# A sparse graph layer on one core: gathers that skip empty lanes, and a rearranged end

## The chip, the cores and the metric

The kernel runs on one core of a Trainium2 chip. The metric is the device time of one execution in microseconds (us). Times are medians over runs on the same chip; the profile is of one more execution.

## The reference, cut to what matters

```python
A = adj + jnp.eye(N)                          # N = 4096, adj has entries 0 and 1, about 0.05% are 1
deg = A.sum(axis=1)
dinv = jnp.where(deg > 0, jax.lax.rsqrt(deg), 0.0)
A = A * dinv[:, None] * dinv[None, :]
R = x[:2048] @ weightr                        # 256 channels in and out
D = x[2048:] @ weightd
h = jnp.concatenate([R, D], axis=0)
out = A @ h + bias
x = _layernorm(x + leaky_relu(out, 0.01), axis=-1)   # over 256 channels, eps 1e-5
```

The matrix of the run has 8341 entries, and no row has more than 6 in one segment of columns.

## The kernel before, in words

The 4096 rows are 32 tiles of 128 rows (`t`, or `R` where a tile's output is meant). The columns are cut into three segments `s` of 1280, 1408 and 1408. The kernel reads the whole matrix once (67 MB) and treats it as sparse from there on.

**The stream** (`for t in range(TILES)`). SyncE loads a tile of the matrix into one of three buffers `raw` when ScalarE has summed and VectorE has searched the tile three before (L217 to L221). ScalarE sums a tile's rows (L283). VectorE finds up to 8 column numbers per row and segment (L495). After every four tiles a list batch turns these numbers into lanes: for each tile and segment up to 128 lanes, each with the number of a source row (`lane_idx`, L533) and the tile's row that it belongs to (`lane_row`, L526); PE helps with three small matmuls (`starts_batch`, `steps_batch`, `lanes_batch`). A lane without an entry has the number of a row of zeros, which stands behind the rows of each table. GpSimd makes `dinv` of two tiles at a time (L451, L453). PE makes the rows of x times weights (`make_rows`), ScalarE scales them by `dinv` (L267), keeps them in `acc` and stores them to tables in DRAM, one for each segment (`store_rows`, L273).

**The products.** GpSimd issues an indirect DMA that fetches 128 rows of 1 KB for a tile and segment into a slot of `ring` (`gather`, L442); with 36 slots it waits until the slot's last rows were used. VectorE builds a 128x128 matrix that is 1 where a lane belongs to a row (`build`, L544, 16 slots). PE adds up in PSUM: the tile's own `acc` through a unit matrix (L362), and for each segment this matrix times the gathered rows (L367); that is one stage (`add_rows`). Where segments are not yet there, ScalarE copies the partial sum back to `acc` (L295) and a later stage goes on from it. `make_plan` sets the order: up to four gathers a tile in the stream (56 in all, 48 stages), the rest, 40 gathers and 32 stages, in a list `late` that runs after the stream. Segment 2 of every tile is in `late`, and for tiles 28 to 31 all three segments.

**The end.** Its unit is a pair of tiles `k`, 16 in all. On VectorE: builds for the next pair, a step that multiplies PSUM by `dinv` and adds the bias (L603, one for each tile), the leaky step (L608), plus x (L611), statistics (L613, L616). In groups of two pairs, VectorE adds eps (L639), GpSimd raises to the power -1/2 (`finish`, L460), VectorE makes the shift (`shift`, L625), ScalarE makes the output (L303), and SyncE stores it (L249). Each engine works through its program in order. GpSimd's `finish` steps stand between its late gathers: one behind the gather that comes 10 after its group's last.

## Time and profile before

| | |
|---|---|
| median of 3 runs | 313.09 us (312.21 to 317.19) |
| profiled execution, its own time | 312.76 us |
| span of its profile | 311.3 us |
| mean granted TensorE clock | 0.802 |
| busy: VectorE, GpSimd | 250.2 us (80%), 123.7 us (40%) |
| busy: ScalarE, PE | 170.0 us (55%), 167.6 us (54%) |

The span runs from the first to the last instruction of the profile. Engines work side by side, so busy times don't add up to it. Times within a profile count from the start of the span.

### The profile page before, as it was taken

How to read it: one execution, taken by the hardware profiler on the slowest of the kernel's cores; microseconds unless marked ns; L12 is line 12 of the kernel's file. 1: busy time of each engine (PE TensorE's matmuls, PEld its weight loads, DVE VectorE, ACT ScalarE, POOL GpSimd, SP SyncE). 2: the span in 40 equal slices, each digit the busy share in tenths (PEclk: the TensorE clock that was granted, in tenths of full speed). 3: DMA queues.
4: the chain of work that ended last, by engine and by line, in shares of the span. 5: the costliest groups of instructions: out<-in, count | busy, mean ns of one | idle time of the engine just before them, and what ended most of it. 6: DMA issues, size and time to landing. Idle time of an engine off the chain costs nothing.

```text
span 311.3 us, 2893 instructions
## 1 busy us (share of the span) xinstructions
PE 167.6 (54%) x658; PEld 128.0 (41%) x658; DVE 250.2 (80%) x547; ACT 170.0 (55%) x193; POOL 123.7 (40%) x157
## 2 busy tenths in 40 slices
PE   1524632633629745375197886965647568556400
PEld 0413422422428544264175665743445356334200
DVE  1798499899899999789979989985019799999920
ACT  2468858868856689579656878782000222222230
POOL 5010110110527306105267756657777776551200
PEclk9999967567558995695687997978758899997855
DMA  7999999999999999999999999999533453342240
GB/s 230 414 414 424 413 416 418 412 418 408 411 410 410 403 416 416 397 421 417 393 421 400 401 409 397 406 362 356 176 108 104 115 166 97 118 136 67 67 135 5
DMA packets 36473, 97.35 MB, mean 313 GB/s; under 512 B 4067, under 2 KB 21094, under 8 KB 36454
## 3 DMA queue, kind: packets, MB, share of 16 engines
q1 hardware_dynamic: 27238, 80.36, 65.5%
q0 software_dynamic: 4608, 12.59, 12.5%
q10 hardware_dynamic: 4608, 4.20, 3.9%
q8 instruction: 6, 0.10, 0.1%
q14 instruction: 13, 0.11, 0.1%
HBM read 88.74 MB, written 8.39 MB: 312 GB/s over the span
## 4 chain that ended last, share of the span: by engine, by line
DMA 33%; DVE 27%; issue 16%; POOL 7%; ACT 5%; PE 5%; SPq 2%; ACTq 1%; DVEq 0%; POOLq 0%
DMA s_raw<-in_adj_dram 32%; DVE s_found L495 9%; POOL s_ring L442 6%; PE s_bank L328 4%; DVE s_z_bufs L603 3%; DVE s_stats L613 3%; ACT s_junk L283 3%; DVE s_z_bufs L611 3%; DVE s_z_bufs L608 3%; DVE s_spread L544 3%; SPq L220 2%; DVE s_reach L516 1%; DMA s_ring<-rows,s_lane_idx 1%; DVE s_stats L616 1%; ACTq L273 1%
## 5 line engine op out<-in xcount | busy, mean ns | idle before, releaser
L495 DVE FIND_INDEX8 s_found<-s_ones,s_raw 128x8 uint32<-128x1416 f32 (+1 forms) x96 | 150.7, 1581 | 0.0
L283 ACT ACTIVATE s_junk<-s_raw 128x4120 bf16<-128x4120 f32 x32 | 116.5, 3641 | 49.9 <-DMA s_raw<-in_adj_dram 49.9
L442 POOL DMA_INDIRECT s_ring<-rows,s_lane_idx x96 | 94.4, 984 | 31.3 <-issue 25.3
L328 PE MATMUL s_bank<-s_weights,s_x_cols 128*128 128x256 f32 x128 | 52.3, 580 | 70.8 <-ACT s_x_cols L260 47.3
L367 PE MATMUL s_bank<-s_ring,s_spread 128*128 128x256 f32 x192 | 65.9, 440 | 35.8 <-DVE s_spread L544 20.4
L328 PEld LDWEIGHTS s_bank<-s_weights,s_x_cols 128*128 128x128 f32 x128 | 36.6, 298 | 81.3 <-issue 69.0
L367 PEld LDWEIGHTS s_bank<-s_ring,s_spread 128*128 128x128 f32 x192 | 39.1, 215 | 52.2 <-DVE s_spread L544 31.7
L362 PE MATMUL s_bank<-s_acc,s_ident 128*128 128x256 f32 x160 | 54.5, 426 | 3.9 <-ACT s_acc L295 3.9
L451 POOL TENSOR_SCALAR s_deg<-s_sums 128x2 f32<-128x2 f32 x16 | 4.1, 255 | 118.7 <-ACT s_junk L283 118.7
L303 ACT ACTIVATE s_y_bufs<-s_z_bufs,s_stats 128x256 f32<-128x256 f32 x32 | 16.7, 590 | 60.1 <-DVE s_stats L625 60.1
L362 PEld LDWEIGHTS s_bank<-s_acc,s_ident 128*128 128x128 f32 x160 | 33.3, 214 | 9.5 <-ACT s_acc L295 4.4
L603 DVE SCALAR_TENSOR_TENSOR s_z_bufs<-s_bank,s_dinv,s_bias_rows 128x256 f32<-128x256 f32 x32 | 13.9, 474 | 15.9 <-PE s_bank L367 15.9
L295 ACT COPY s_acc<-s_bank 128x256 f32<-128x256 f32 x48 | 14.6, 398 | 13.0 <-PE s_bank L367 10.1
L544 DVE TENSOR_SCALAR s_spread<-s_lanes,s_lane_row 128x128 f32<-128x128 f32 x96 | 21.4, 287 | 0.0
L460 POOL TENSOR_TENSOR s_stats<-s_stats,s_half_neg 128x4 f32<-128x4 f32 (+1 forms) x9 | 8.7, 970 | 22.3 <-DVE s_stats L639 22.2
L316 PE MATMUL s_bank<-s_ident,s_x_early 128*128 128x128 f32 x64 | 13.1, 340 | 5.8 <-POOL s_lane_cells L422 5.8
L316 PEld LDWEIGHTS s_bank<-s_ident,s_x_early 128*128 128x128 f32 x64 | 10.2, 185 | 9.1 <-POOL s_lane_cells L422 5.8
L267 ACT ACTIVATE s_acc<-s_bank,s_dinv 128x256 f32<-128x256 f32 x32 | 13.2, 461 | 1.1 <-POOL s_dinv L453 1.1
L613 DVE BATCH_NORM_STATS2 s_stats<-s_z_bufs 128x6 f32<-128x256 f32 x32 | 12.0, 418 | 0.5
L510 DVE CAST s_start<-s_bank 128x12 f16<-128x12 f32 x8 | 1.3, 168 | 13.8 <-PE s_bank L336 13.8
L453 POOL TENSOR_TENSOR s_dinv<-s_deg,s_half_neg 128x2 f32<-128x2 f32 x16 | 11.8, 739 | 1.3
L260 ACT COPY s_x_cols<-s_bank 128x512 f32<-128x512 f32 x16 | 9.2, 575 | 4.7 <-PE s_bank L316 4.7
(58 smaller groups left out, 98.7 us busy)
## 6 DMA issues: line engine op xcount, KB each, us to landing
s_raw<-in_adj_dram SPq DMA_DIRECT2D x64, 704.0 KB, 12.0
s_raw<-in_adj_dram SPq DMA_DIRECT2D x32, 640.0 KB, 9.7
s_x_early<-in_x_dram SPq DMA_DIRECT2D x8, 512.0 KB, 11.1
rows<-s_acc ACTq DMA_DIRECT2D x32, 128.0 KB, 7.1
out_dram<-s_y_bufs SPq DMA_DIRECT2D x16, 256.0 KB, 2.3
s_raw<-in_x_dram SPq DMA_DIRECT2D x1, 2048.0 KB, 18.3
s_ring<-rows,s_lane_idx POOLq DMA_INDIRECT x96, 5.8
s_raw<-in_x_dram SPq DMA_DIRECT2D x1, 1536.0 KB, 15.0
```

What stands on the lines that cost most here:

```text
L283: nc.scalar.activation(junk[:, :], raw[:, t % RAW, :], ACT.Abs, accum_out=sums[:, t:t + 1]).then_inc(sum_ok, 1)
L295: nc.scalar.copy(acc[:, R, :], y_ps_of(stage)).then_inc(acc_ok, 1)
L303: i = nc.scalar.activation(y_bufs[:, k % 4, v * C:(v + 1) * C], z_bufs[:, k % 4, v * C:(v + 1) * C], ACT.Identity, bias=stat(k, 20 + v), s ...
L316: i = nc.tensor.transpose(xT_bank[:, (v * KC + k) * P:(v * KC + k + 1) * P], x_early[:, g % 2, 2 * m % BATCH + v, k * P:(k + 1) * P], iden ...
L328: i = nc.tensor.matmul(h_banks[m % 2][:, v * C:(v + 1) * C], x_cols[:, m % 2, v * KC + k, :], weights[:, side, k, :], start=(k == 0), stop ...
L362: nc.tensor.matmul(y_ps_of(k), ident[:, :], acc[:, R, :], start=True, stop=False, skip_group_check=True)
L367: i = nc.tensor.matmul(y_ps_of(k), spread[:, built_at[R, s] % S_RING, :], rows, start=False, stop=s == segs[-1], skip_group_check=True)
L442: nc.gpsimd.indirect_dma_start(rows, None, tables[s], bass.IndirectOffsetOnAxis(ap=lane_idx[:, R * NS + s:R * NS + s + 1], axis=0)).then_i ...
L495: return nc.vector.max_index(found[:, t // BATCH % 2, t % BATCH, s, :], ones[:, 0:K], seg_cols(t, s, K))
L544: nc.vector.tensor_scalar(spread[:, n_built % S_RING, :], lanes32[:, :], lane_row[:, R * NS + s:R * NS + s + 1], None, ALU.is_equal).then_ ...
L603: i = nc.vector.scalar_tensor_tensor(zk[:, v * C:(v + 1) * C], y_ps_of(N_EARLY + n), dinv[:, ENDS[n]:ENDS[n] + 1], bias_rows[:, :], ALU.mu ...
L613: i = nc.vector.bn_stats(stat(k, 6 * v, 6), zk[:, v * C:(v + 1) * C])
```

## The change

1. **Skipped lanes.** An empty lane's number is now out of the table's bounds, and the gather gets a bound (`bounds_check`) and leaves such a lane's part of the slot as it was. So the zero rows and their stores go, `ring` is cleared once at the start, and an empty lane's `lane_row` gets 256 added, so that no row claims it: in each list batch two small steps in place of one copy.
2. **Order of the end.** Tiles 0 to 27 come first in the list of ends, then 28 to 31; the late gathers begin with two of tile 28, then segment 2 of tiles 0 to 27, then what is left of 28 to 31. `ring` has 40 slots, `spread` 20, builds are made 8 stages ahead.
3. **Another form of the norm.** With `root` = deg x dinv, the sum is kept without its factor `dinv`: z = leaky(sum + root x bias) + root x x, and eps is multiplied by deg. The bias is added by PE, as a diagonal matrix of `root` (made by GpSimd, 4 slots) times the bias rows, in each tile's first stage (28 in the stream, 4 in the end).
4. **Another division of the end.** ScalarE copies a pair's sums out of PSUM into `raw` buffer 1 (8 pairs), five pairs ahead of its output steps, which write in place.

```diff
-RING = 36
-S_RING = 16
+RING = 40
+S_RING = 20
+DIAGS = 4
+Z_PAIRS = 8
+U_AHEAD = 5
+S_AHEAD = 8
...
-    ends = rest[:12] + full + rest[12:]
-    late = [(R, s) for R in full for s in todo[R // 2 * 2]] + [(R, NS - 1) for R in ends]
+    ends = rest + full
+    first = [(R, s) for R in full for s in todo[R // 2 * 2]]
+    late = first[:2] + [(R, NS - 1) for R in rest] + first[2:] + [(R, NS - 1) for R in full]
...
-                    sp.wait_ge(consts, N_CONSTS)
-                    for s in range(NS):
-                        sp.dma_start(tables[s][WIDTHS[s]:WIDTHS[s] + 1, :], zeros[:, :]).then_inc(zero_st, 16)
...
-            for k in range(TILES // 2):
+            def sums_out(k):
+                act.wait_ge(y_ps, N_EARLY + 2 * k + 2)
+                if k >= Z_PAIRS:
+                    act.wait_ge(stored[k % Z_PAIRS], 16 * (k // Z_PAIRS))
+                nc.scalar.copy(z_pair(k), y_pair(k)).then_inc(u_ok, 1)
+
+            def normal(k):
                 act.wait_ge(shift_ok, group_of[k] + 1)
...
+            for k in range(PAIRS + U_AHEAD):
+                if k < PAIRS:
+                    sums_out(k)
+                if k >= U_AHEAD:
+                    normal(k - U_AHEAD)
...
                 nc.tensor.matmul(y_ps_of(k), ident[:, :], acc[:, R, :], start=True, stop=False, skip_group_check=True)
+                if k in first_no:
+                    pe.wait_ge(diag_ok, first_no[k] + 1)
+                    nc.tensor.matmul(y_ps_of(k), diag[:, first_no[k] % DIAGS, :], bias_rows[:, :],
+                                     start=False, stop=False, skip_group_check=True)
...
+            nc.gpsimd.memset(ring[:, :, :], 0.0).then_inc(ring_ok, 1)
...
-                    bass.IndirectOffsetOnAxis(ap=lane_idx[:, R * NS + s:R * NS + s + 1], axis=0)).then_inc(landed, 16)
+                    bass.IndirectOffsetOnAxis(ap=lane_idx[:, R * NS + s:R * NS + s + 1], axis=0),
+                    bounds_check=WIDTHS[s] - 1, oob_is_err=False).then_inc(landed, 16)
+
+            def make_diag(k):
+                n = first_no[k]
+                R = stage_segs[k][0]
+                pool.wait_ge(root_ok, R // 2 + 1)
+                if n >= DIAGS:
+                    pool.wait_ge(y_ps, firsts[n - DIAGS] + 1)
+                nc.gpsimd.tensor_scalar(diag[:, n % DIAGS, :], ident[:, :], root[:, R:R + 1], None,
+                                        ALU.mult).then_inc(diag_ok, 1)
...
+                    nc.gpsimd.tensor_tensor(root[:, both], deg[:, both], dinv[:, both], ALU.mult).then_inc(root_ok, 1)
+                for _ in VISITS[t]:
+                    if seen in first_no:
+                        make_diag(seen)
...
             for n, (R, s) in enumerate(LATE):
                 gather(R, s)
+                if n >= 24 and tail_firsts:
+                    make_diag(tail_firsts.pop(0))
...
-                nc.vector.tensor_copy(lane_row[:, cells_of(j)], lane_cols[:, :, K + 2])
...
+                then(nc.vector.tensor_tensor(kk[:, :], lane_idx[:, cells_of(j)],
+                                             widths[:, :, :].rearrange("p b s -> p (b s)"), ALU.is_ge))
+                nc.vector.scalar_tensor_tensor(lane_row[:, cells_of(j)], kk[:, :], float(2 * P), lane_cols[:, :, K + 2],
+                                               ALU.mult, ALU.add).then_inc(lane_ok, 1)
...
             def ending(k):
...
-                    i = nc.vector.scalar_tensor_tensor(zk[:, v * C:(v + 1) * C], y_ps_of(N_EARLY + n),
-                                                       dinv[:, ENDS[n]:ENDS[n] + 1], bias_rows[:, :],
-                                                       ALU.mult, ALU.add)
...
+                dve.wait_ge(u_ok, k + 1)
                 then(nc.vector.scalar_tensor_tensor(zk, zk, SLOPE, zk, ALU.mult, ALU.max))
...
-                then(nc.vector.tensor_tensor(zk, zk, x_late(2 * k), ALU.add))
                 for v in range(2):
-                    i = nc.vector.bn_stats(stat(k, 6 * v, 6), zk[:, v * C:(v + 1) * C])
+                    R = ENDS[2 * k + v]
+                    i = nc.vector.scalar_tensor_tensor(z_pair(k, v, 1), x_late(2 * k + v, 1), root[:, R:R + 1],
+                                                       z_pair(k, v, 1), ALU.mult, ALU.add)
+                then(i)
+                for v in range(2):
+                    i = nc.vector.bn_stats(stat(k, 6 * v, 6), z_pair(k, v, 1))
```

How the order moves. GpSimd, from the last `dinv` of the stream to its last step, before (L442 is a gather, L460 a `finish`; the first 4 of the 26 gathers belong to the stream):

```order
L453 TENSOR_TENSOR s_dinv<-s_deg,s_half_neg 128x2
L442 DMA s_ring<-rows,s_lane_idx 128x256 x26
L460 TENSOR_TENSOR s_stats<-s_stats,s_half_neg 128x2x2
L442 DMA s_ring<-rows,s_lane_idx 128x256 x4
...
L442 DMA s_ring<-rows,s_lane_idx 128x256 x2
L460 TENSOR_TENSOR s_stats<-s_stats,s_half_neg 128x2x2 x2
L460 TENSOR_TENSOR s_stats<-s_stats,s_half_neg 128x2 x2
```

The same place now (L476 is a gather, L505 `root`, L487 a diagonal, L514 a `finish`):

```order
L498 TENSOR_TENSOR s_dinv<-s_deg,s_half_neg 128x2
L476 DMA s_ring<-rows,s_lane_idx 128x256 x4
L505 TENSOR_TENSOR s_root<-s_deg,s_dinv 128x2
L487 TENSOR_SCALAR s_diag<-s_ident,s_root 128x128 x2
L476 DMA s_ring<-rows,s_lane_idx 128x256 x16
L514 TENSOR_TENSOR s_stats<-s_stats,s_half_neg 128x2x2
L476 DMA s_ring<-rows,s_lane_idx 128x256 x4
...
L476 DMA s_ring<-rows,s_lane_idx 128x256
L487 TENSOR_SCALAR s_diag<-s_ident,s_root 128x128
...
L476 DMA s_ring<-rows,s_lane_idx 128x256 x4
L514 TENSOR_TENSOR s_stats<-s_stats,s_half_neg 128x2x2
L514 TENSOR_TENSOR s_stats<-s_stats,s_half_neg 128x2 x2
```

The first `finish` has moved from behind 22 late gathers to behind 16, three small steps stand ahead of the late gathers, and four diagonals, each behind one gather, stand among the later ones.

VectorE, one pair of the end before (L544 builds, L625 `shift`):

```order
L544 TENSOR_SCALAR s_spread<-s_lanes,s_lane_row 128x128 x2
L603 SCALAR_TENSOR_TENSOR s_z_bufs<-s_bank,s_dinv,s_bias_rows 128x256 x2
L608 SCALAR_TENSOR_TENSOR s_z_bufs<-s_z_bufs 128x512
L611 TENSOR_TENSOR s_z_bufs<-s_z_bufs,s_raw 128x512
L613 BN_STATS s_stats<-s_z_bufs 128x6 x2
L616 BN_AGGR s_stats<-s_stats 128x2 x2
L625 SCALAR_TENSOR_TENSOR s_stats<-s_stats 128x2x2
```

And now (L604 builds, L680 `shift`):

```order
L604 TENSOR_SCALAR s_spread<-s_lanes,s_lane_row 128x128 x2
L659 SCALAR_TENSOR_TENSOR s_raw<-s_raw 128x512
L664 SCALAR_TENSOR_TENSOR s_raw<-s_raw,s_root 128x256 x2
L668 BN_STATS s_stats<-s_raw 128x6 x2
L671 BN_AGGR s_stats<-s_stats 128x2 x2
L680 SCALAR_TENSOR_TENSOR s_stats<-s_stats 128x2x2
```

The two steps that read PSUM are gone from VectorE, the addition of x became two steps of half the width, and all of them read and write `raw`.

## Rows read from the trace of the kernel before

**Rows 1.** Busy time by stage: us, busy (x instructions) of each engine, PEclk, DMA.

```profile
core 0: us, PE busy (x) PEld busy (x) DVE busy (x) ACT busy (x) POOL busy (x), PEclk, DMA share, GB/s
20.00:200.00 180.00, 104.15 (x441) 82.67 (x442) 164.43 (x301) 133.69 (x138) 59.57 (x76) 0.78 1.03 411
92.00:112.00 20.00, 17.76 (x78) 14.25 (x79) 19.90 (x41) 13.78 (x15) 9.55 (x12) 0.91 1.03 409
...
212.00:232.00 20.00, 9.76 (x36) 7.12 (x37) 2.86 (x14) 1.84 (x6) 15.12 (x17) 0.67 0.65 207
232.00:300.00 68.00, 39.35 (x138) 28.20 (x136) 61.11 (x183) 16.66 (x32) 36.55 (x37) 0.88 0.38 112
300.00:311.00 11.00, 0.00 (x0) 0.00 (x0) 0.00 (x0) 0.00 (x0) 0.00 (x0) 0.50 0.12 39
```

**Rows 2.** Timeline of GpSimd: start us, us, what [idle before <-releaser].

```profile
216.42 0.95 POOL L442 DMA_INDIRECT s_ring<-rows,s_lane_idx  x1 [0.30 <-issue]
...
231.52 0.95 POOL L442 DMA_INDIRECT s_ring<-rows,s_lane_idx  x1 [0.30 <-issue]
...
243.01 0.95 POOL L442 DMA_INDIRECT s_ring<-rows,s_lane_idx  x1 [0.31 <-issue]
243.99 1.04 POOL L460 TENSOR_TENSOR s_stats<-s_stats,s_half_neg 128x4 f32<-128x4 f32 x1
245.22 1.02 POOL L442 DMA_INDIRECT s_ring<-rows,s_lane_idx  x1 [0.18 <-issue]
...
267.94 1.48 POOL L442 DMA_INDIRECT s_ring<-rows,s_lane_idx  x1 [0.19 <-issue]
```

**Rows 3.** Timeline of VectorE: the end's first step, and one pair.

```profile
232.56 0.88 DVE L603 SCALAR_TENSOR_TENSOR s_z_bufs<-s_bank,s_dinv,s_bias_rows 128x256 f32<-128x256 f32 x2 [15.88 <-PE s_bank L367]
...
266.54 0.48 DVE L544 TENSOR_SCALAR s_spread<-s_lanes,s_lane_row 128x128 f32<-128x128 f32 x2
266.93 0.87 DVE L603 SCALAR_TENSOR_TENSOR s_z_bufs<-s_bank,s_dinv,s_bias_rows 128x256 f32<-128x256 f32 x2
267.83 0.69 DVE L608 SCALAR_TENSOR_TENSOR s_z_bufs<-s_z_bufs 128x512 f32<-128x512 f32 x1
268.56 0.69 DVE L611 TENSOR_TENSOR s_z_bufs<-s_z_bufs,s_raw 128x512 f32<-128x512 f32 x1
269.29 0.75 DVE L613 BATCH_NORM_STATS2 s_stats<-s_z_bufs 128x6 f32<-128x256 f32 x2
...
270.44 0.48 DVE L544 TENSOR_SCALAR s_spread<-s_lanes,s_lane_row 128x128 f32<-128x128 f32 x2
```

**Rows 4.** The chain that ended last, at the first gather of the end.

```profile
226.49 2.99 DMA s_ring<-rows,s_lane_idx
```

**Rows 5.** The same chain at its end: start us, us, what.

```profile
294.04 0.79 DVE s_z_bufs L603 x2
...
298.07 1.14 ACT s_y_bufs L303 x2
299.21 0.49 ACTq L202
```

**Rows 6.** Groups by line: xcount | busy us, mean ns | idle before.

```profile
L260 ACT COPY s_x_cols<-s_bank 128x512 f32<-128x512 f32 x16 | 9.2, 575 | 4.7 <-PE s_bank L316 4.7
L413 POOL TENSOR_SCALAR_AFFINE_SELECT s_ident<-s_ident 128x128 f32<-128x128 f32 x1 | 0.3, 293 | 0.2 <-POOL s_half_neg L411 0.2
```

**Rows 7.** Timeline of PE, a matmul being two records: in the stream, in the end.

```profile
96.30 0.60 PE L362 MATMUL s_bank<-s_acc,s_ident 128*128 128x256 f32 x2
96.73 0.59 PE L367 MATMUL s_bank<-s_ring,s_spread 128*128 128x256 f32 x2
...
230.60 1.06 PE L362 MATMUL s_bank<-s_acc,s_ident 128*128 128x256 f32 x2
231.46 1.06 PE L367 MATMUL s_bank<-s_ring,s_spread 128*128 128x256 f32 x2
```

**Rows 8.** Gathers of the whole span (ns min/median/max), and their DMA queue.

```profile
L442 POOL DMA_INDIRECT s_ring<-rows,s_lane_idx x96: 942/953/1487, 82.0 to 277.5; - x96
...
q0 software_dynamic: 4608, 12.59, 12.5%
```

**Rows 9.** Timeline of GpSimd at the start of the stream.

```profile
3.67 2.06 POOL L422 IOTA s_lane_cells<- 128x1536 f16 x1
...
21.60 0.23 POOL L451 TENSOR_SCALAR s_deg<-s_sums 128x2 f32<-128x2 f32 x1 [15.87 <-ACT s_junk L283]
```

More of the change, by code:

```diff
@@ L90, in sparse_path @@
     built_at = {g: n for n, g in enumerate(built)}
+    firsts = [k for k, m in enumerate(earlier) if m < 0]
+    first_no = {k: n for n, k in enumerate(firsts)}
     built_upto = [max(built_at[R, s] for s in segs) + 1 for R, segs in stage_segs]
-    tables = [nc.dram_tensor(f"rows{s}", [WIDTHS[s] + 1, C], f32, kind="Internal").ap() for s in range(NS)]
+    tables = [nc.dram_tensor(f"rows{s}", [WIDTHS[s], C], f32, kind="Internal").ap() for s in range(NS)]
     raw = sb("raw", [P, RAW, ROW])
@@ L130, in sparse_path @@
     marks = sb("marks", [P, 4])
-    stats = sb("stats", [P, 4, 24])
-    z_bufs = sb("z_bufs", [P, 4, 2 * C])
-    y_bufs = sb("y_bufs", [P, 4, 2 * C])
+    stats = sb("stats", [P, Z_PAIRS, 24])
+    root = sb("root", [P, TILES])
+    diag = sb("diag", [P, DIAGS, P])
     HALF_X = TILES // 2
@@ L155, in sparse_path @@
     ring_ld = [sem(f"ring_ld{k}") for k in range(RING)]
-    spread_ok, y_ps, acc_ok, z_ok = sem("spread_ok"), sem("y_ps"), sem("acc_ok"), sem("z_ok")
+    spread_ok, y_ps, acc_ok, u_ok = sem("spread_ok"), sem("y_ps"), sem("acc_ok"), sem("u_ok")
+    root_ok, diag_ok = sem("root_ok"), sem("diag_ok")
     var_ok, rstd_ok, shift_ok, y_ok = sem("var_ok"), sem("rstd_ok"), sem("shift_ok"), sem("y_ok")
-    stored = [sem(f"stored{k}") for k in range(4)]
+    stored = [sem(f"stored{k}") for k in range(Z_PAIRS)]
     link, bad_ok, bad_ps, flag_ok = sem("link"), sem("bad_ok"), sem("bad_ps"), sem("flag_ok")
-    N_CONSTS = 14
+    N_CONSTS = 13
+    PAIRS = TILES // 2
     GROUPS_END = [(2 * q, 2 * q + 1) for q in range(TILES // 4 - 1)] + [(TILES // 2 - 2,), (TILES // 2 - 1,)]
@@ L174, in stat, with z_pair @@
     def stat(k, n, m=1):
-        return stats[:, k % 4, n:n + m]
+        return stats[:, k % Z_PAIRS, n:n + m]
     def stat_group(q, n, m):
         ks = GROUPS_END[q]
-        return stats[:, ks[0] % 4:ks[0] % 4 + len(ks), n:n + m]
+        first = ks[0] % Z_PAIRS
+        return stats[:, first:first + len(ks), n:n + m]
+    def z_pair(k, v=0, m=2):
+        first = (2 * (k % Z_PAIRS) + v) * C
+        return raw[:, 1, first:first + m * C]
     def seg_cols(t, s, more=0):
@@ L249, in _ @@
                 sp.dma_start(out_v[ENDS[2 * k] // 2],
-                             y_bufs[:, k % 4, :].rearrange("p (v n) -> p v n", v=2)).then_inc(stored[k % 4], 16)
-            for k in range(4):
-                sp.wait_ge(stored[k], 16 * TILES // 8)
+                             z_pair(k).rearrange("p (v n) -> p v n", v=2)).then_inc(stored[k % Z_PAIRS], 16)
+            for k in range(Z_PAIRS):
+                sp.wait_ge(stored[k], 16 * PAIRS // Z_PAIRS)
         @block.scalar
@@ L455, in _ @@
                     gather(R, s)
+                if t % 2 == 1:
+                    m = t // 2
+                    both = slice(2 * m, 2 * m + 2)
+                    pool.wait_ge(pow_ok, m + 1)
+                    nc.gpsimd.tensor_tensor(root[:, both], deg[:, both], dinv[:, both], ALU.mult).then_inc(root_ok, 1)
+                for _ in VISITS[t]:
+                    if seen in first_no:
+                        make_diag(seen)
+                    seen += 1
             def finish(q):
@@ L585, in _ @@
             nc.vector.tensor_tensor(marks[:, 2:3], marks[:, 0:1], marks[:, 1:2], ALU.max).then_inc(bad_ok, 1)
-            dve.wait_ge(bias_ld, 16)
-            for k in range(2):
+            for k in range(S_AHEAD):
                 build(N_EARLY + k)
+            dve.wait_ge(root_ok, PAIRS)
             X_PARTS = []
@@ L638, in _ @@
                 if k == GROUPS_END[q][-1]:
-                    nc.vector.tensor_scalar(stat_group(q, 16, 2), means(q, 1), EPS, None, ALU.add).then_inc(var_ok, 1)
+                    first, m = GROUPS_END[q][0], len(GROUPS_END[q])
+                    nc.vector.scalar_tensor_tensor(
+                        stat_group(q, 16, 2),
+                        deg[:, 2 * first:2 * (first + m)].rearrange("p (k v) -> p k v", v=2), EPS, means(q, 1),
+                        ALU.mult, ALU.add).then_inc(var_ok, 1)
             while shifted < len(GROUPS_END):
```

39 lines of the change are left out of this document (18 added, 21 removed).

## The prediction

> **What bounds the kernel now.** I read the busy time by stage first. From 20 to 200 us the 16 DMA engines are full (share 1.03, 411 GB/s) and VectorE is busy for 164.4 of 180 us, so adjacency stream and VectorE are nearly level there. From 212 to 232 us every engine except GpSimd (15.1 of 20 us) is mostly idle; from 232 to 300 us VectorE is busy for 61.1 of 68 us; the last 11 us hold no work [rows 1]. The end is therefore two pieces in a row: a wait for gathers, then VectorE.
>
> GpSimd's timeline gives the first piece. The 40 late gathers begin at 216.42; from there to 231.52 it starts 13 of them, so 12 distances make 15.10 us, 1.258 us each, of which 0.95 is busy [rows 2]. The first eight are for tiles 28 to 31, so tile 0's last segment comes ninth, at 226.49, and lands 2.99 us later [rows 4]; VectorE has waited 15.88 us when its first pair starts at 232.56 [rows 3].
>
> The second piece is VectorE's program for a pair of tiles: builds 0.39 us, two bias steps from PSUM 0.90, leaky 0.73, x added 0.73, then statistics and a small step 1.15, in all 3.90 from 266.54 to 270.44 [rows 3]. Sixteen of these make 62 us. The last pair takes 5.17 us from its first step (294.04) to the end of ScalarE's last output (299.21); the span ends 12.1 us later [rows 5]. I keep these 12.1.
>
> **The change part by part: the end.** The copy out of PSUM goes to ScalarE, as one 512-wide copy of 0.575 us a pair (the row has the same shape, read from PSUM) [rows 6]. ScalarE has 16.7 us of work in 68, so 16 copies (9.2 us) fit beside it [rows 1]. VectorE loses 0.90 us a pair. The 0.73 us addition becomes two 256-wide scalar_tensor_tensor steps: halves of the 512-wide one would be 0.69 together, the PSUM form costs 0.87 for two [rows 3]; I take 0.80. A pair is then 0.39 + 0.73 + 0.80 + 1.15 = 3.07 us.
>
> GpSimd no longer has eight gathers of tiles 28 to 31 in front, only two. Before its late gathers it now has one small product (root) and two diagonal products; a 128x128 pass of GpSimd has a row of 0.293 us [rows 6], so three of them and their gaps are about 1.2 us (0.6 to 2.0). The late gathers start at 216.4 + 1.2 = 217.6. The ring of 40 makes each late gather wait for an early stage only, which PE has done by then, so no ring wait is left. VectorE's lane indices of the last batch are now later by about 0.4 us and PE's four diagonal matmuls before them by 1.7 us at 0.43 each [rows 7], which the 1.2 us on GpSimd about cover.
>
> The gathers of tiles 0 and 1 are third and fourth: the second of them starts at 217.6 + 3 x 1.26 = 221.4 and lands at 224.4, or, I allow, up to 3 us later while the x loads and row stores are still under way. With 1.5 us for PE and the copy, VectorE's first pair starts between 226 and 229; I take 227.5 instead of 232.56. At 3.07 us each VectorE alone would start its last pair at 273.6.
>
> GpSimd is then the later one. All 40 late gathers must be issued; six of the inverse-root steps stand between them, each lengthening a start-to-start distance from 1.26 to 2.21 us (243.01 to 245.22), so 0.95 [rows 2]; and four diagonals at about 0.35. The last gather starts at 217.6 + 39 x 1.26 + 6 x 0.95 + 4 x 0.35 = 273.8 against 277.5 before [rows 8]. It lands at 276.8; PE's matmul (0.43 to 0.9) and the copy (0.58) with their semaphores need 1.5, so the last pair can start at 278.3. VectorE meanwhile follows GpSimd: each shift waits in order for an inverse root that stands behind four gathers (4 x 1.26 + 0.95 = 5.99 us for two pairs, against 6.14 on VectorE), so they are level. Behind a waiting shift stand VectorE's next builds and pairs, and PE and ScalarE behind those. The pair before last ends at about 278.5, so the last one is not held longer.
>
> The last pair from there: 5.17 less the 0.79 of the two bias steps, plus 0.07 = 4.45 us [rows 5]; ScalarE ends at 278.5 + 4.45 = 283.0, and I add 0.6 because the outputs of the pairs before it, 1.14 us each, are now queued close ahead of it: 283.6. That is 15.6 us before 299.21.
>
> **The stream.** The matrix has 8341 entries over 96 gathers of 128 lanes, so 32% of the lanes are empty. The gathers' queue holds 12.5% of 16 engines' span [rows 8], 0.405 us of all engines for each. If the empty lanes' share goes, the 52 gathers inside the stream give back 52 x 0.405 x 0.32 = 6.7 us of DMA time. Bounds: 6.7 if DMA alone set the pace, 0 if VectorE does or if skipped lanes still cost their time. Against it, VectorE gets about 0.4 us in each of eight list batches (two small steps in place of a copy), 3.2 us, none of it free where VectorE is full. PE gets 28 diagonal matmuls, 12.2 us at 0.43 [rows 7], within 104 busy of 180 us [rows 1], but 12 of them stand in three successive tile steps around 92 to 112 us, where PE is busy for 17.8 of 20 us [rows 1]: I put 1 to 2 us on VectorE's wait for the list starts that PE makes behind them. GpSimd waits there for PE before it may reuse a diagonal, with the next gathers queued behind it. I take the sum as zero, with -6.7 and +5 as ends.
>
> At nothing: clearing the ring, 10240 elements a partition. GpSimd wrote 1536 half-words in 2.06 us, 1.34 ns each, so 13.7 us; it is idle for 15.87 us from there until the first row sums, which hides it [rows 9]; were it over that, the first tiles' scaling would be late by the excess. The three zero stores, the other variance step and the bias load's earlier wait are too small or too early.
>
> Sum: 311.3 - 15.6 = 295.7 of span, 1.46 us more for the run (312.76 against 311.3), 297.2; the median of the runs shown is 0.3 above the profiled one, and I add 0.5 for PE, whose matmuls in the end take 0.86 instead of 0.43 us where its granted clock is the lower one (230.60 to 231.46) [rows 7]. Forecast 298.
>
> **What a gather costs when lanes are skipped** no row shows, and forty stand in a row on the path. From below: if the 0.95 shrank with the lanes, 0.65, and the pitch 0.95; from above: the dearest gather seen, 1.487 [rows 8], which came beside VectorE's 512-wide steps [rows 2, 3], and the pitch 1.79. I take 1.26, since 942 and 953 ns are its lowest and median. The Trainium skill (DMA: Bandwidth & Descriptors, Anatomy of one DMA) says that many descriptors can be emitted before their incremental cost shows; by it the pitch stays 1.26 and the time 298, and the shrinking gather of the first rival is excluded. No run here shows it yet.
>
> **Rivals.**
> First, skipped lanes make gathers shorter on GpSimd. Then VectorE sets the end: last pair at 273.6, ScalarE's end at 273.6 + 4.45 = 278.0, another 5.6 us: 292. For it: work per lane; against it: a fixed part in 0.95 that no row separates. 18%.
>
> Second, the stream pays: VectorE's additions and PE's clusters are not hidden, and skipping gives no DMA time back: +5, so 303. For it: VectorE at 164 of 180 us. Against it: SyncE's loads are issued well ahead. 14%.
>
> Third, the other side: the check of each index makes gathers dearer, or the busier VectorE holds GpSimd up more often, towards 1.487. Each 0.1 us costs 40 x 0.1 = 4 us in the end, so 15 us are gone from +0.38 per gather; at +0.53 it is 21.2 us: 298 + 21 = 319, and the gathers of the stream's last tiles, which stand ahead of the late ones, take it to 321. 9%, and 9% for in between, 307 to 319.
>
> Fourth, the change doesn't do what it says: the gathers still cost all lanes everywhere. The end does not rest on that, so the time is the forecast's.
>
> **How the numbers follow.** The forecast with 295 to 302 has 50%, the first rival 18 (288 to 295), the second 14 (302 to 307), in between 9, the third 9. Two per cent is 6.3 us, about what a measurement can tell: faster is below 306.8, same to 319.4. Faster: 50 + 18 + 13 = 81, less 3 for the unknown gather price; same 13, slower 9. The range 288 to 309 leaves out the third rival and most of the case between.
>
> **What would show it.** Right: late gathers at a pitch near 1.26 with no ring wait; VectorE's first pair near 227.5; a pair near 3.1 us; the last gather near 274 and ScalarE's end near 284. Wrong: a gather's mean above 1.1 us or below 0.85; VectorE waiting at shifts for several us each; late gathers that begin more than 3 us after 217.6; a first row sum or `dinv` delayed by the clearing.

## The result, and the profile after

The changed kernel takes 308.45 us (median of 11 runs, 307.49 to 310.66) against 312.54 (11 runs, 312.01 to 317.19) for the one before on the same chip: ratio 0.988, 95% interval 0.985 to 0.990. That is 4.1 us gained where 15 were forecast; 308.45 lies inside the range, 10.4 us from the forecast. The profiled execution took 308.44 us, its span is 307.0.

Busy time by stage, answering to [rows 1]:

```profile
core 0: us, PE busy (x) PEld busy (x) DVE busy (x) ACT busy (x) POOL busy (x), PEclk, DMA share, GB/s
20.00:200.00 180.00, 110.16 (x475) 89.49 (x476) 169.17 (x312) 133.05 (x137) 78.94 (x112) 0.75 1.02 401
...
212.00:232.00 20.00, 14.76 (x64) 10.59 (x63) 8.48 (x35) 3.95 (x10) 15.89 (x19) 0.91 0.46 142
232.00:300.00 68.00, 39.34 (x134) 27.64 (x132) 46.41 (x152) 24.50 (x46) 45.18 (x44) 0.81 0.34 105
```

The end did what the change is for: VectorE falls from 61.1 to 46.4 of 68 us, and ScalarE rises to 24.5. The stream gained nothing: GpSimd is busy for 78.9 instead of 59.6 us there, and VectorE for 4.7 us more. DMA moves 401 instead of 411 GB/s, 1.8 MB less in these 180 us; that is about what the 52 gathers there skip (an estimate by their number: 52/96 of 4.03 MB, 2.2 MB), and its share stays full, 1.02. GpSimd's row of gathers now lasts longest, so its timeline comes next, answering to [rows 2]:

```profile
210.24 1.98 POOL L487 TENSOR_SCALAR s_diag<-s_ident,s_root 128x128 f32<-128x128 f32 x2
212.31 0.23 POOL L496 TENSOR_SCALAR s_deg<-s_sums 128x2 f32<-128x2 f32 x1
...
218.65 0.20 POOL L505 TENSOR_TENSOR s_root<-s_deg,s_dinv 128x2 f32<-128x2 f32 x1
218.82 1.24 POOL L487 TENSOR_SCALAR s_diag<-s_ident,s_root 128x128 f32<-128x128 f32 x2
220.23 1.08 POOL L476 DMA_INDIRECT s_ring<-rows,s_lane_idx  x1 [0.17 <-issue]
221.61 1.01 POOL L476 DMA_INDIRECT s_ring<-rows,s_lane_idx  x1 [0.31 <-issue]
222.93 1.01 POOL L476 DMA_INDIRECT s_ring<-rows,s_lane_idx  x1 [0.30 <-issue]
...
259.74 1.56 POOL L476 DMA_INDIRECT s_ring<-rows,s_lane_idx  x1 [0.17 <-issue]
261.35 0.62 POOL L487 TENSOR_SCALAR s_diag<-s_ident,s_root 128x128 f32<-128x128 f32 x1
262.14 1.08 POOL L476 DMA_INDIRECT s_ring<-rows,s_lane_idx  x1 [0.17 <-issue]
...
282.20 1.01 POOL L476 DMA_INDIRECT s_ring<-rows,s_lane_idx  x1 [0.30 <-issue]
```

The late gathers begin at 220.23 and the last starts at 282.20; 217.6 and 273.8 were forecast. Two gathers in a row are 1.31 us apart, and some last 1.5. The groups behind this (nanoseconds: least, median, most), with the diagonals and the gathers' queue, answering to [rows 6, 8]:

```profile
L476 POOL DMA_INDIRECT s_ring<-rows,s_lane_idx x96: 994/1006/1557, 82.2 to 282.2; - x96
...
L487 POOL TENSOR_SCALAR s_diag<-s_ident,s_root 128x128 f32<-128x128 f32 x32 | 20.6, 651 | 2.7 <-PE s_bank L401 2.3
...
q0 software_dynamic: 4608, 8.56, 9.1%
```

The queue moves 8.56 instead of 12.59 MB, 32% less, so the lanes are skipped; yet each gather holds GpSimd for 1.006 instead of 0.953 us (medians). VectorE's first pair, a wait at a `shift`, and two further pairs, answering to [rows 3]:

```profile
228.40 0.69 DVE L659 SCALAR_TENSOR_TENSOR s_raw<-s_raw 128x512 f32<-128x512 f32 x1 [6.92 <-ACT s_raw L320]
...
242.84 0.16 DVE L680 SCALAR_TENSOR_TENSOR s_stats<-s_stats 128x4 f32<-128x4 f32 x1 [4.93 <-POOL s_stats L514]
...
246.53 0.68 DVE L659 SCALAR_TENSOR_TENSOR s_raw<-s_raw 128x512 f32<-128x512 f32 x1
...
249.77 0.68 DVE L659 SCALAR_TENSOR_TENSOR s_raw<-s_raw 128x512 f32<-128x512 f32 x1
```

A pair takes 3.2 us. VectorE waits at a `shift` for 4.93 us, and once more for 2.58 (265.01), because the inverse root stands behind GpSimd's gathers. GpSimd itself never waits for VectorE between its first late gather and its last, so these waits do not lengthen its row. Next PE at the end (a matmul is two records; idle before it in brackets):

```profile
271.10 1.03 PE L401 MATMUL s_bank<-s_ring,s_spread 128*128 128x256 f32 x4
280.85 1.22 PE L401 MATMUL s_bank<-s_ring,s_spread 128*128 128x256 f32 x2 [8.72 <-DMA s_ring<-rows,s_lane_idx]
281.86 1.06 PE L392 MATMUL s_bank<-s_acc,s_ident 128*128 128x256 f32 x2
282.72 1.06 PE L395 MATMUL s_bank<-s_bias_rows,s_diag 128*128 128x256 f32 x2
283.57 2.18 PE L401 MATMUL s_bank<-s_ring,s_spread 128*128 128x256 f32 x6
285.59 0.59 PE L392 MATMUL s_bank<-s_acc,s_ident 128*128 128x256 f32 x2
286.02 0.59 PE L395 MATMUL s_bank<-s_bias_rows,s_diag 128*128 128x256 f32 x2
...
288.61 1.46 PE L401 MATMUL s_bank<-s_ring,s_spread 128*128 128x256 f32 x6
```

PE waits 8.72 us for the last segment of tile 28, whose gather is fourth from last (278.09). Behind that one matmul stand, in program order, five matmuls each for tiles 29, 30 and 31, most of whose operands have long landed. The heap runs from 280.85 to 290.10, at first with the granted clock at the lower of its levels (1.2 GHz) after the idle stretch: from tile 29's unit matmul to the next step is 0.86 us (281.86 to 282.72), from tile 30's 0.43 (285.59 to 286.02). The granted clock of the two stretches (third from last number; 1.00 is 2.4 GHz):

```profile
281.00:285.00 4.00, 4.00 (x10) 0.50 0.25 71
286.00:290.00 4.00, 4.00 (x19) 1.00 0.19 66
```

The chain that ended last goes on from there, answering to [rows 5]:

```profile
290.10 0.58 ACT s_raw L320
290.69 4.43 ACT s_raw L325 x9
295.12 0.49 ACTq L220
295.61 0.98 ACT s_raw L325 x2
```

The last pair's sums are out at 290.7. Twelve output steps of ScalarE follow (pairs 10 to 15), the last pair's own two at their end; ScalarE ends at 296.6, forecast 283.6. On its timeline:

```profile
290.58 6.00 ACT L325 ACTIVATE s_raw<-s_raw,s_stats 128x256 f32<-128x256 f32 x12
```

### The profile page after: what moved, and what is told of

Read it like the earlier page. It is cut to its first block, busy times and chain, and to the rows that moved or that the text cites. A ratio compares the mean times of both kernels' runs of the same rounds, so it can differ in the third digit from the quotient of the medians.

```text
span 307.0 us, 3181 instructions
## 1 busy us (share of the span) xinstructions
PE 178.8 (58%) x722; PEld 138.0 (45%) x722; DVE 250.3 (82%) x539; ACT 179.1 (58%) x209; POOL 163.2 (53%) x205
## 3 DMA queue, kind: packets, MB, share of 16 engines
q0 software_dynamic: 4608, 8.56, 9.1%
q10 hardware_dynamic: 4608, 4.20, 4.0%
## 4 chain that ended last, share of the span: by engine, by line
issue 21%; POOL 18%; DMA 18%; DVE 17%; PE 14%; ACT 6%; ACTq 1%; SPq 1%; POOLq 0%; DVEq 0%
DMA s_raw<-in_adj_dram 16%; POOL s_ring L476 12%; DVE s_found L552 11%; PE s_bank L356 6%; PE s_bank L401 4%; DVE s_pay L548 3%; POOL s_diag L487 3%; PE s_bank L392 2%; ACT s_junk L298 2%; DMA s_ring<-rows,s_lane_idx 2%; ACT s_raw L325 2%; POOL s_stats L514 1%; PE s_bank L395 1%; ACTq L288 1%; SPq L238 1%
## 5 line engine op out<-in xcount | busy, mean ns | idle before, releaser
L476 POOL DMA_INDIRECT s_ring<-rows,s_lane_idx x96 | 100.9, 1051 | 31.1 <-issue 25.8
L356 PE MATMUL s_bank<-s_weights,s_x_cols 128*128 128x256 f32 x128 | 50.5, 564 | 64.9 <-ACT s_x_cols L275 42.5
L401 PE MATMUL s_bank<-s_ring,s_spread 128*128 128x256 f32 x192 | 63.7, 427 | 22.6 <-DMA s_ring<-rows,s_lane_idx 21.4
L320 ACT COPY s_raw<-s_bank 128x512 f32<-128x512 f32 x16 | 9.4, 585 | 42.1 <-PE s_bank L401 42.1
L395 PE MATMUL s_bank<-s_bias_rows,s_diag 128*128 128x256 f32 x64 | 20.3, 401 | 3.4 <-POOL s_diag L487 3.4
L487 POOL TENSOR_SCALAR s_diag<-s_ident,s_root 128x128 f32<-128x128 f32 x32 | 20.6, 651 | 2.7 <-PE s_bank L401 2.3
L604 DVE TENSOR_SCALAR s_spread<-s_lanes,s_lane_row 128x128 f32<-128x128 f32 x96 | 21.8, 297 | 0.0
L659 DVE SCALAR_TENSOR_TENSOR s_raw<-s_raw 128x512 f32<-128x512 f32 x16 | 11.0, 686 | 13.0 <-ACT s_raw L320 13.0
L325 ACT ACTIVATE s_raw<-s_raw,s_stats 128x256 f32<-128x256 f32 x32 | 16.9, 594 | 3.6 <-DVE s_stats L680 3.6
L395 PEld LDWEIGHTS s_bank<-s_bias_rows,s_diag 128*128 128x128 f32 x64 | 12.7, 202 | 6.5 <-POOL s_diag L487 4.6
L664 DVE SCALAR_TENSOR_TENSOR s_raw<-s_raw,s_root 128x256 f32<-128x256 f32 x32 | 14.3, 489 | 0.6
```

The source lines that it names most:

```text
L325: i = nc.scalar.activation(z_pair(k, v, 1), z_pair(k, v, 1), ACT.Identity, bias=stat(k, 20 + v), scale=stat(k, 18 + v))
L356: i = nc.tensor.matmul(h_banks[m % 2][:, v * C:(v + 1) * C], x_cols[:, m % 2, v * KC + k, :], weights[:, side, k, :], start=(k == 0), stop ...
L395: nc.tensor.matmul(y_ps_of(k), diag[:, first_no[k] % DIAGS, :], bias_rows[:, :], start=False, stop=False, skip_group_check=True)
L401: i = nc.tensor.matmul(y_ps_of(k), spread[:, built_at[R, s] % S_RING, :], rows, start=False, stop=s == segs[-1], skip_group_check=True)
L476: nc.gpsimd.indirect_dma_start(rows, None, tables[s], bass.IndirectOffsetOnAxis(ap=lane_idx[:, R * NS + s:R * NS + s + 1], axis=0), bounds ...
L487: nc.gpsimd.tensor_scalar(diag[:, n % DIAGS, :], ident[:, :], root[:, R:R + 1], None, ALU.mult).then_inc(diag_ok, 1)
```

## The experiments

Each run was timed beside the kernel before on the same chip, but not all on one chip; the kernel before had medians of 312.4 to 312.7 us beside them. "Last row sums" is the start of ScalarE's row sums of tile 31 in the one profile of the run, a mark of how long the stream took, and "last gather" the start of that gather.

| run | us | ratio to before [95%] | last row sums | last gather |
|---|---|---|---|---|
| before | 312.5 | | 205.79 | 277.5 |
| changed | 308.45 | 0.988 [0.985, 0.990] | 207.01 | 282.2 |
| e1, before with skipping only | 316.47 | 1.011 [1.006, 1.016] | 207.04 | 282.0 |
| e17, before with the list steps only | 313.52 | 1.005 [1.002, 1.007] | 206.29 | 278.3 |
| e7, changed, zero rows, no bound | 308.11 | 0.983 [0.980, 0.986] | 209.41 | 281.6 |
| e11, e7 with the old list steps | 306.07 | 0.980 [0.977, 0.983] | 205.75 | 279.5 |
| e8, changed, nearly all lanes skipped | 302.99 | 0.969 [0.966, 0.972] | 198.20 | 277.8 |
| e2, changed, no bias | 302.06 | 0.964 [0.960, 0.968] | 207.74 | 278.2 |
| e4, diagonals by ScalarE | 305.11 | 0.975 [0.971, 0.979] | 208.32 | 278.6 |
| e13, bias at the last stage | 305.81 | 0.978 [0.977, 0.980] | 207.47 | 280.7 |
| e3, PE's order of the last stages | 305.09 | 0.975 [0.971, 0.978] | 207.79 | 283.1 |
| e9, full tiles in the middle | 307.13 | 0.982 [0.978, 0.986] | 206.82 | 281.7 |
| e12, full tiles tile by tile | 304.68 | 0.976 [0.973, 0.979] | 207.39 | 282.3 |
| e10, first version of all | 303.64 | 0.970 [0.965, 0.974] | 211.13 | 278.7 |
| e14, second | 300.89 | 0.963 [0.962, 0.965] | 205.71 | 277.9 |
| e15, third, no skipping | 298.20 | 0.955 [0.953, 0.956] | 205.79 | 275.2 |
| e16, third, with skipping | 300.25 | 0.962 [0.959, 0.965] | 206.62 | 277.8 |
| e18, changed, ring cleared by ScalarE | 309.87 | 0.994 [0.990, 0.997] | 208.57 | 282.8 |
| e19, e16, ring cleared by ScalarE | 301.75 | 0.966 [0.963, 0.968] | 208.19 | 278.7 |

### What skipping costs: e1, e17, e7, e11, e8

e1 puts part 1 of the change alone into the kernel before.

> The kernel before with the skipped lanes alone (bound on the gather, ring cleared once, the two list steps), nothing of the end moved. Theory A (the price of skipping is small and the stream gives nothing back): gathers at 1.00 us instead of 0.95, a pitch of 1.31 instead of 1.26, so 0.05 x 9 late gathers ahead of VectorE's first pair; the list steps cost up to 3 us, the lighter DMA gives back as much; 311 to 315 us. Rival B (the lighter DMA is worth its 6.7 us in the stream): 306 to 308 us. Rival C (the check makes gathers dear): a mean above 1.1 us and over 316 us.

It is 3.7 us slower than before, more than theory A allowed, without the dear gathers of rival C (their mean is 1.045 us): skipping alone is a loss. Its profile shows where most of it arises. The late gathers begin 3.1 us later than before, and the first of them waited for VectorE's last list:

```profile
219.48 1.00 POOL L438 DMA_INDIRECT s_ring<-rows,s_lane_idx  x1 [1.98 <-DVE s_lane_row L532]
```

VectorE's first pair starts 3.2 us later (235.74). e17 takes from e1 only what VectorE does for the lists:

```diff
-nc.vector.tensor_copy(lane_row[:, cells_of(j)], lane_cols[:, :, K + 2])
+then(nc.vector.tensor_tensor(kk, lane_idx[:, cells_of(j)], widths, ALU.is_ge))
+nc.vector.scalar_tensor_tensor(lane_row[:, cells_of(j)], kk, 256.0, lane_cols[:, :, K + 2], ALU.mult, ALU.add)
```

> The kernel before with the two further list steps of VectorE alone; nothing skipped, no bounds check. If they are what the stream lost (VectorE is busy 53 to 57 of each 60 us there): the last row sums start 1.2 to 3.7 us later than 205.8 and the time is 314 to 316. If the gathers' own check is: row sums at 205.8, time within 0.8 us of before, 312 to 313.3.

1.1 us, the last row sums half a microsecond later: between the two answers. So the list steps are about a third of the 3.7, by intervals that leave 0.6 to 2.2 us for them. They alone put the end of the last list at 215.76 instead of 214.82; in e1 it is at 218.71. What else holds it up there is not separated. e7 and e11 go the other way and take skipping out of the changed kernel, first the gathers' part, then the list steps too:

```diff
-bounds_check=WIDTHS[s] - 1, oob_is_err=False).then_inc(landed, 16)
+).then_inc(landed, 16)
-nc.gpsimd.memset(ring[:, :, :], 0.0).then_inc(ring_ok, 1)
```

> The changed kernel with row 1 of the change undone in the gathers alone: empty lanes gather a row of zeros again, no bounds check, no clearing of the ring; the two further list steps on VectorE stay. Theory A (a gather with a bounds check holds GpSimd about 0.05 us longer, 40 of them in a row in the second half): the gather's median returns from 1.006 to about 0.955 us, the last gather starts about 2 us earlier, time 305.5 to 307. Rival L (what skipping costs is the stream's 1.2 us, through VectorE's two further list steps, and the wait for the last list): within 0.7 us of the changed kernel's 308.4, the last tile's row sums still near 207.0. Rival B (skipping does lighten the DMA): 310 to 314.

> As the run before, and the two further list steps on VectorE are gone too, so that nothing of the skipping is left and the rest of the change stands alone. Theory A with the cost of skipping alone that e1 gave (3.7 us): about 304.7; of it the list steps give 1 to 2 us, with the last tile's row sums back near 205.8 and no wait for the last list ahead of the first late gather. If the list steps cost nothing: the same as the run before, 305.5 to 307, row sums near 207.

The gather is back at its old price in both (e7, the group of gathers):

```profile
L481 POOL DMA_INDIRECT s_ring<-rows,s_lane_idx x96: 942/953/1479, 83.6 to 281.6; - x96
```

e11 wins 2.4 us, e7 only 0.3 by its median (1.4 by its ratio): its profiled stream ended 2.4 us later than the changed kernel's, which ate the gathers' gain in that execution. Whether the skipped 4 MB relieve the stream is not settled by these: from e7 to the changed kernel the row sums come 2.4 us earlier, from e17 to e1 0.75 later, one profile each. e8 asks what a gather's time depends on:

```diff
-bounds_check=WIDTHS[s] - 1, oob_is_err=False
+bounds_check=0, oob_is_err=False
```

> The changed kernel with the bounds check set so low that nearly every lane of every gather is skipped (the neighbours' rows are left out of the sums): nothing else changes. If GpSimd's time per gather follows the lanes that it writes: the median falls well under 1.006 us (0.7 or less) and the time by 8 us or more, near 300. If it is set by 128 lanes, skipped or not: the median stays 1.00 us, the second half's gathers start where they did, and only their landing (2.7 to 3.0 us) may shorten: 306 to 308.5.

```profile
L476 POOL DMA_INDIRECT s_ring<-rows,s_lane_idx x96: 994/1006/1930, 82.9 to 277.8; - x96
...
q0 software_dynamic: 4608, 0.06, 1.0%
```

With next to nothing moved, the gather takes the same 1.006 us and as many packets: GpSimd pays for 128 lanes and, with a bound, 0.05 us on top. So far as expected. Not expected was the time, 303: the stream ended 8.8 us earlier. Taking 8.5 MB away does help; the 4 MB that the change takes away did not beat its costs. Of the 8.8 us only 4.0 reach the first late gather (216.22): the last tiles' row sums end at 201.96, but GpSimd comes to their `deg` only at 205.89, without an idle stretch before it.

### What the diagonals cost: e2, e4, e13

e2 leaves the bias out, with its diagonals and matmuls; e4 has ScalarE make them, in the stream, and GpSimd makes `root` ahead of a tile's gathers; e13 adds the bias at each tile's last stage, from diagonals that ScalarE makes after the stream.

```diff
-    firsts = [k for k, m in enumerate(earlier) if m < 0]
+    firsts = []                                                  # e2
+    firsts = list(range(N_EARLY, len(stage_segs)))               # e13
```

> The changed kernel without the bias: GpSimd makes no diagonals and PE multiplies none; the output lacks the bias. Theory A (diagonals are what the forecast undersized): late gathers begin near 217.6 instead of 220.2, the four diagonals between them (0.8 us each with their gap) go, PE has 4 matmuls fewer behind the last waits (1.7 to 3.4 us): 8 us less, 300 to 302 us. Rival B (the gathers' own price and GpSimd held up by VectorE is what was undersized): 2 to 3 us less, 305 to 307 us.

> The changed kernel; ScalarE makes the diagonals (32 slots, two a pair right after it has stored the pair's rows), GpSimd none. Theory A: GpSimd is 20.6 us lighter, its late gathers begin about 2 us earlier (the last list batch, not GpSimd, is then what they wait for, near 218.4) and end 3.2 us earlier: 5 us less, 303 to 304 us; ScalarE's 32 steps (11 us) stay hidden in the stream. Rival B (ScalarE's extra steps delay its row sums and the stream): no gain, 307 to 311 us.

> The changed kernel with the bias added at each tile's last stage instead of its first, the 32 diagonals made by ScalarE in one row after the last row sums, and sqrt(deg) ahead of the gathers on GpSimd. Theory D (the diagonals cost 5 to 6 us of GpSimd and VectorE's and ScalarE's time in the stream, as the kernel without bias showed): the last gather starts near 278.2, as without bias, the last row sums near 207.0, time 302.0 to 303.5. Rival (32 passes of 0.35 us on ScalarE, 11 us after the stream, hold up the first pairs, and 64 more products on TensorE wait for them): 304 to 307, the first pair on VectorE after 231.

Without bias 6.4 us go, 4.0 of them by an earlier last gather. Only 0.65 of these are there at the first late gather, which now waits for the last list:

```profile
219.58 1.02 POOL L476 DMA_INDIRECT s_ring<-rows,s_lane_idx  x1 [1.06 <-DVE s_lane_row L592]
```

The other 3.4 come from the row of late gathers itself, 58.6 us from the first to the last instead of 62.0. e4 gets 3.3 where 5 were expected; its first late gather starts at 219.85, and its row takes 58.75 us. In e13 the rival won: all 32 diagonals stood ahead of the first pair's sums, VectorE's first pair began at 235.41, and GpSimd then waited for VectorE's variances.

### What PE's heap costs: e3, e9, e12

e3 changes PE's program alone: for the last four stages it first does everything except the last segment. (The sums come out changed by this; the run shows the time of the order alone.)

> The changed kernel; PE does the unit, bias and first two segments' matmuls of the last four stages before it waits for any of their last segments. Theory A (16 matmuls queued behind the wait for tile 28's last segment, 9.2 us from its landing to the last sum): the last sum comes 1 us after the last gather landed, 4 us earlier: 304 to 305 us. Rival B (VectorE's pair and the outputs behind it set the end anyway): under 1.5 us less, 307 to 308.5 us.

3.4 us. e9 moves the full tiles (28 to 31, all of whose segments are in `late`) to the middle, e12 leaves them last and issues their gathers tile by tile:

```diff
-    late = first[:2] + [(R, NS - 1) for R in rest] + first[2:] + [(R, NS - 1) for R in full]
+    late = first[:2] + [(R, NS - 1) for R in rest] + [g for R in full for g in first + [(R, NS - 1)]
+                                                      if g[0] == R and g not in first[:2]]        # e12
```

> The changed kernel with tiles 28 to 31 taken up in the middle of the end (after the first 20 of the others) rather than last; the diagonals of their bias move with them. Theory P (the heap on TensorE, 16 products of stages 28 to 31 behind the wait for tile 28's last segment, costs about 4 us at the end): no heap, the last product within 2 us of the last gather's landing, 304 to 306. Rival (the heap hides behind ScalarE's own queue of the last pairs): 307.5 or more.

> The changed kernel with one line of the plan altered: the last four tiles' gathers come tile by tile (28's last segment right after its first ones) instead of all last segments at the very end. The gathers' number, their pace on GpSimd and the end of the last one stay. Theory P (the heap on TensorE behind the wait for tile 28's last segment costs 3 to 4 us): no wait over 5 us on TensorE near the end other than one per tile, the last product within 2 us of the last landing, 304 to 306. Rival (ScalarE's twelve queued outputs behind the last sums set the end, whatever TensorE does): 307 or more.

e9 came between its two answers and only moved the heap: ScalarE waited 13.1 us for sums in the middle, then six pairs came within 13 us, and VectorE needs 3.2 for each. e12's last gather starts when the changed kernel's does, and the end is 3.8 us earlier. The chain that ended last, of e12:

```profile
282.33 2.89 DMA s_ring<-rows,s_lane_idx
285.26 0.71 PE s_bank L402 x2
286.00 0.59 ACT s_raw L321
286.58 4.43 ACT s_raw L326 x9
```

From the last gather's start to the copied sums it is now 4.25 us; 4.5 was forecast, 8.5 is what the changed kernel took. What is left, ten outputs of earlier pairs queued behind the copy, is ScalarE's order.

### All together: e10, e14, e15, e16

e10 has no skipping, e4's diagonals, e9's order, and ScalarE's last sums ahead of four pairs' outputs. e14 has e13's bias and e12's order in place of e4's and e9's. e15 is e14 with 24 of the diagonals where ScalarE waits for the last early sums:

```diff
+                if t == TILES + 2:
+                    act.wait_ge(root_ok, PAIRS)
+                    for n in range(24):
+                        make_diag(n)
```

> The changed kernel without any of the skipping, its diagonals made by ScalarE, tiles 28 to 31 in the middle, and ScalarE's last three sums ahead of the steps that write earlier tiles out. If the four costs add (skipping 3.7, diagonals 3.3, heap 3, ScalarE's order about 0.8): 308.4 - 10.8, near 297.6; the last gather would start near 274.5. If they overlap in GpSimd's chain: 299 to 302.

> The changed kernel without any of the skipping, the bias and its diagonals as in the run before, the last four tiles' gathers tile by tile, and ScalarE's last sums ahead of the outputs of pairs 12 to 15. By the sum of the parts (skipping 2.4 to 3.7, diagonals 5 to 6, heap 3): 296.5 to 298.5; row sums back near 205.8, the last gather near 274, the last product near 278.5. If VectorE's 16 pairs become the bound: 16 x 3.2 us from 228 end at 279.5, so not before that; then 299 to 300.

> The run with everything (no skipping, bias at the last stage with ScalarE's diagonals, last four tiles tile by tile, ScalarE's last sums first), with 24 of the diagonals made in the stretch in which ScalarE waits for the last early sums and the other 8 beside the later pairs. Theory F (GpSimd's row of gathers and the last pair set the end, as forecast): the first pair on VectorE near 225, no wait of GpSimd for VectorE's variance, last gather near 275, 297.5 to 299.5. Rival (another limit stands behind: the last landing, TensorE at its low clock and the last pair): the last gather starts under 276.5 and the time still stays above 300.

> As the run before, with skipping: lanes without an entry skipped, bounds check, ring cleared, the two further list steps. If skipping costs 0.05 us per gather and 1 to 2 us of the stream: 3 to 4 us over the run before, 301 to 303. If its cost was particular to the plan of the changed kernel: within 1 us of it.

e10 (expected 297.6, or 299 to 302) lost its gain twice: to the middle heap, and to the stream, where ScalarE's diagonals stand; its last row sums are at 211.13, against 205.71 in e14, which has the diagonals behind the stream. e14 (expected 296.5 to 300) was held by the late first pair (232.65). e15 came as expected, at 298.20 us (297.77 to 298.51), 4.5% under the kernel before. Its chain:

```profile
275.21 3.65 DMA s_ring<-rows,s_lane_idx
278.91 1.24 PE s_bank L422 x2
280.17 0.59 ACT s_raw L334
280.79 0.70 DVE s_raw L659
281.51 0.89 DVE s_raw L664 x2
282.43 0.76 DVE s_stats L668 x2
283.69 1.64 ACT s_raw L339 x3
285.34 0.49 ACTq L223
```

That is the forecast's chain: last gather, landing, one matmul, the copy, one pair. e16, with skipping, is 2.05 us dearer, less than the 3 to 4 expected, which confirms the loss: its last gather starts 2.6 us later. Of these, 2.2 are there at the first late gather (216.99 in e15), which waits for the last list:

```profile
219.18 1.00 POOL L492 DMA_INDIRECT s_ring<-rows,s_lane_idx  x1 [1.68 <-DVE s_lane_row L591]
```

So here, as in e1, skipping costs more through the last list than through the 0.05 us of each gather.

### The clearing of the ring: e18, e19

The changed kernel's timelines of VectorE and GpSimd, near the start:

```profile
5.60 8.51 DVE L548 TENSOR_SCALAR s_pay<-s_own_lane 128x12 f16<-128x12 f32 x1 [4.33 <-POOL s_lane_cells L455]
...
14.22 1.49 DVE L552 FIND_INDEX8 s_found<-s_ones,s_raw 128x8 uint32<-128x1288 f32 x1
...
5.43 8.63 POOL L458 MEMSET s_ring<- 128x10240 f32 x1
```

A VectorE step of 0.2 us takes 8.51 beside GpSimd's clearing, and the first find starts at 14.22 instead of 6.95. e18 and e19 have ScalarE clear the ring:

```diff
-nc.gpsimd.memset(ring[:, :, :], 0.0).then_inc(ring_ok, 1)
+nc.scalar.copy(ring[:, n, :], zero[:, :]).then_inc(ring_ok, 1)      # 40 times
```

> The changed kernel with the ring cleared by ScalarE in 40 copies of 256 elements (half before its first work, the rest two at a time between the first row sums) instead of one step of GpSimd. Theory C (GpSimd's 8.63 us hold VectorE's step of 5.60 us for 8.51 us, the first find starts 7 us late, and VectorE, nearly full in the stream, does not make it all good): the first find at 7 us, VectorE busy near 53 of 60 us from 20 to 80 as before, last row sums between 203.5 and 206.3 instead of 207.0, time 305.5 to 307.5. Rival (made good by 80 us, since both kernels are full of VectorE work from 40 us on): row sums at 207, time within 0.7 us of 308.4.

> The version with skipping and all mended ends (e16), with the ring cleared by ScalarE as in the run before. Theory C: 1 to 3 us under e16's 300.25, about level with the one without skipping, 298.2. Rival: the same as e16, and skipping costs 2 us over the gathers' pace alone.

The hold is gone (first find at 6.98 in e18), and VectorE is busy for 52.6 of the 60 us from 20 to 80 again, as before the change; in the changed kernel, where it makes good what the hold cost, it is 56.8, which is 4.2 of the 4.7 us found above. Yet both are 1.4 to 1.5 us slower, their last row sums 1.6 us later. The theory that the hold costs the stream its 1.2 us fell, as far as these runs can tell: ScalarE's 40 copies have a price of their own, and a clearing that costs neither engine was not tried.

## Why the prediction was wrong, by its own steps

In the profiled executions the forecast was 297.2 us (before 0.8 was added) and 308.44 came, 11.2 us more. The time fell into the stretch from 307 to 319, to which the prediction gave 9%; under 306.8 had 78%. The steps add up to the 11.2 within 0.1:

| step | forecast | measured | us |
|---|---|---|---|
| first late gather | 217.6 | 220.23 | +2.6 |
| from it to the last | 56.2 | 61.97 | +5.8 |
| from there to the copied sums | 4.5 | 8.49 | +4.0 |
| from there to ScalarE's end | 5.3 | 5.9 | +0.6 |
| from there to the end of the span | 12.1 | 10.4 | -1.7 |

**The step that failed in kind** is "PE's matmul (0.43 to 0.9) and the copy (0.58) with their semaphores need 1.5". It priced the last gather's matmul as if nothing stood before it. The new order puts four last segments at the very end, and PE's program, in tile order, has everything of tiles 29 to 31 behind tile 28's. The order of `late` was in the diff, and I asked only when the last gather would come, not what would be queued behind the first of the last four. e3 and e12 show it: 3.4 and 3.8 us of the 4.0.

**The diagonals were mis-sized**: 0.293 us of an affine select stood for a product that takes 0.651. Four at the end cost 2.4 us instead of 1.4 of the 61.97; without them (e2, e4) that stretch is 3.2 to 3.4 us shorter, so the gathers around them go faster too. Ahead of the late gathers, GpSimd was behind when tile 31's row sums came: its two diagonals at 210.24 waited for PE in between and took 1.98 us, so `deg` came at 212.31, 2.7 us later than before (1.2 of it the stream's). I had named that wait for the stream and not for its last tiles. The diagonals are not all of the 2.6, though: in e2 and e4 GpSimd makes none, and the first late gather still starts at 219.58 and 219.85. The next thing to be waited for is **the last list**. I had put it 2.1 us later than before (0.4 and 1.7) and covered; it was complete 3.6 us later (218.39 against 214.82). What held it up is open. e2 puts the bias with all it brings at 6.4 us.

**The pitch** was 1.31, not 1.26: 39 x 0.05 = 2.0 us. With six inverse roots at 0.97 and the diagonals, 61.97 - 51.1 - 5.8 - 2.4 leaves 2.7 us, which are single gathers of 1.05 to 1.56 us, all of them after 232 but the first, where VectorE runs its pairs. The longest two, 1.49 at 232.10 and 1.56 at 259.74, begin 0.1 us after a 512-wide step of VectorE (232.01 and 259.66), and the three from 238.03 on, while VectorE waits, take 1.00 to 1.01; that VectorE is the cause no run separates. This is the third rival's mechanism at a small part of its price: the mean of a gather is 1.051 us, and 1.1 was named as a sign of being wrong. The first rival (fewer lanes, shorter gathers) is refuted by e8. The Trainium skill (DMA: Bandwidth & Descriptors, Anatomy of one DMA) says that a lot of descriptors can be emitted before their cost shows. No run here tests that, since the queue counts 4608 packets whether lanes are skipped or not; the 0.05 us of the bound the page does not price.

**The stream as net nothing** was nearly right by its row sums: 1.2 us worse, inside the bounds. That the lighter DMA pays for the rest was not shown: the list steps alone cost 1.1 us (e17), and what the skipped 4 MB give back these runs do not settle. (28 diagonal matmuls at 0.43 are 12.0 us, not 12.2; nothing rests on it.)

**What held**: VectorE's first pair at 228.40 (227.5), a pair at about 3.2 us (3.07), its steps L664 0.88 (0.80), the landing near 2.8 us, no ring wait of note, an end bound by GpSimd's row of gathers and, in e15, then by one pair. Of the signs of being wrong one showed: VectorE waited at shifts for 4.93 and 2.58 us, without a cost, since GpSimd's row ended later. With the failed terms mended, e15 has its last gather at 275.2 (273.8) and takes 298.2 us. It has no skipping, though, so that its time is the forecast's is in part luck: with skipping, 300.25 is the best that these runs reached.

**The clearing** was called hidden because GpSimd is idle. It took 8.63 us (13.7 estimated), and the first `dinv` was not late (21.95 against 21.91). But it held VectorE, which the forecast, looking at GpSimd's idle time alone, had not seen. What that hold costs in the end no run shows.

## What to carry to other kernels

Where an order of transfers is changed, read the consumer's program in its own order: what stands behind the first operand that comes late is paid after it, however early its own operands landed. On an engine that issues gathers one after another, every small step between them is paid in full, so put such steps on an engine that waits at that time, and not ahead of what it is waited for. Skipping lanes saves bytes, not GpSimd's time: here a third of the lanes was a loss (e1, e16), and only nearly all of them, in e8, a gain. And where one stage of a kernel hands over to the next, look for what is ready last: here the last list, not the gathers, held the start of the late row in e1, e2 and e16.
